# The last step of a fused attention and mixture-of-experts kernel, written out apart from its loop

## The chip, the core and the metric

One core of a Trainium2 chip runs the whole program. The metric is device time in microseconds (us) of one execution; less is better. The engines are PE (TensorE, matrix products), DVE (VectorE), ACT (ScalarE), POOL (GpSimd) and SP (SyncE, which here only issues DMAs). Each engine works through its own list of instructions in order, and semaphores are the only thing that holds one engine back for another.

## What is computed

Two layers run over `x` of 16 batches of 512 tokens with 128 features, each with a residual: linear attention with a gate, then a feed-forward layer in which every token goes through a shared part and through 2 of 8 routed experts. Only the end of the second layer matters here:

```python
routed = jnp.zeros_like(xf).at[dispatch.reshape(-1)].add(contrib.reshape(-1, h))
shared = jax.nn.silu(x @ sg) * (x @ su) @ sd
return shared + SCALE * routed.reshape(b, s, h)
...
x = x + _layernorm(_L0_ffn_ref(_layernorm(x, axis=-1), ...), axis=-1)
```

## The kernel before

Three stages follow each other. The first does attention for all 16 batches and the shared part for the first 8 of them, whose results stay in SBUF (`shared`). The second runs the 8 experts and scatters their rows to `routed_y` in DRAM. The third, which the change is about, does the shared part for the other 8 batches and finishes all 16.

The third stage has 8 steps (`HB`), numbered g = 0 to 7 here. Each step finishes two batches, one of either kind: KEPT (batch g, shared part already in SBUF) and FRESH (batch g + 8, shared part computed in this step). Steps 0 and 1 are written out, steps 2 to 7 are one loop on each engine (`Fori(2, HB)`), and what step 7 leaves over is written out behind the loop.

A step has 8 units (`CS`), c = 0 to 7, each one slice of 128 hidden features. A unit passes from engine to engine: PE does the gate and up products (L2013 to L2015, three products each, since values are split in a high and a low part), ACT takes the silu into `gated` (L1636), DVE multiplies by the up product into `hid` (L1832), ACT rounds it to `h_hi` (L1629), and the rest `h_lo` is subtracted by DVE (L1840) or, in units 3, 5 and 7 (`POOLS`), by POOL (L1720). PE sums it up three units later (`shared_down`). After unit 7's down product ACT copies the sum to `y_t` (L1629) and PE turns it into rows (L2042).

Finishing a batch is a chain over three engines: DVE adds the two routed rows, weighted by `wts`, to the shared part (`mix_first` L1851, then `mix_second` L1861, four instructions of 128x128 each, into `z`); ACT sums the squares (`squares_of` L1655, four instructions, each followed by a read of the accumulator); DVE scales the sums (`variance` L1868); POOL raises them to the power -1/2 (`powers` L1713); DVE multiplies, adds the residual and writes `fin` (`final` L1875, four instructions); SP stores `fin` (L1530). SP loads the routed rows of a batch (L1524, 512 KB) as soon as the batch of the same kind before it has passed `mix_second`; its list alternates loads and stores. In a loop step, this work stands between the units: KEPT 7 is mixed beside units 6 and 7, and FRESH 6 beside units 3 and 4. FRESH 7 is mixed, squared, scaled and stored behind the loop, since its shared part comes only out of unit 7.

"KEPT 7" below means the KEPT batch of step 7, "silu 7" the silu of unit 7 of step 7. The step's helper functions, as they stand, are these.

## Time and profile before

| what | us |
|---|---|
| median of 3 runs | 697.59 |
| lowest and highest run | 694.45, 699.68 |
| the profiled execution | 696.02 |
| its span in the profile | 694.1 |

The span is the part that the profiler records, from the first instruction to the last; the profiled execution's own time is 1.9 us more. All times of day below are us from the span's start. A row of a timeline gives start, duration, engine, line, operation, written and read tiles, and, in square brackets, how long the engine had been idle before it and whose end let it go. Consecutive rows of DVE and ACT overlap by some 0.1 us, since a duration runs to the end of the write.

### The profile page before, as it was taken

To read this page: it belongs to the slowest core of one execution; us is meant where nothing else is said; L and a number is where in the kernel's file an instruction comes from. 1 tells how busy PE (TensorE), PEld (TensorE's weight loads), DVE (VectorE), ACT (ScalarE), POOL (GpSimd) and SP (SyncE) were. 2 spreads that over 40 slices of the span, in tenths; PEclk is the share of its full clock that TensorE was granted. 3 is DMA by queue.
4 is the path that set the end of the run, shared out by engine and by line. 5 is a ranking of instruction groups with operands and counts; after the bars stand their busy time and mean duration, and the time that the engine had idled before them with its cause. 6 is when DMAs were issued, how large, how long until landed. Compare 5 with 4: busy or idle time off the path is not lost.

```text
span 694.1 us, 14017 instructions
## 1 busy us (share of the span) xinstructions
PE 633.3 (91%) x3268; PEld 494.4 (71%) x3268; DVE 546.5 (79%) x1885; ACT 479.4 (69%) x1175; POOL 415.8 (60%) x378
## 2 busy tenths in 40 slices
PE   3679999999999999988399999999999899999990
PEld 1456777777777777755288888888888677777760
DVE  4659998888898988896167787778776499999993
ACT  2878888888888888753266676667666466666661
POOL 3427887777777778888315666766766533333331
PEclk9989999999999999999699999999999999999996
DMA  6812212222226000000122322332210222222221
GB/s 183 343 47 93 66 65 74 73 72 76 72 73 226 10 7 9 9 6 4 43 74 90 97 78 90 106 97 80 83 46 27 87 77 91 91 91 91 91 92 45
DMA packets 29909, 55.16 MB, mean 79 GB/s; under 512 B 6380, under 2 KB 13564, under 8 KB 29868
## 3 DMA queue, kind: packets, MB, share of 16 engines
q1 hardware_dynamic: 23212, 44.13, 19.3%
q0 software_dynamic: 6656, 10.57, 4.4%
q8 instruction: 16, 0.26, 0.2%
q14 instruction: 25, 0.20, 0.1%
HBM read 26.17 MB, written 31.78 MB: 83 GB/s over the span
## 4 chain that ended last, share of the span: by engine, by line
PE 37%; DVE 4%; issue 4%; ACT 2%; POOL 2%; DVEq 1%; DMA 0%; POOLq 0%; ACTq 0%
PE bank L1946 8%; PE bank L1947 8%; PE bank L1948 8%; PE bank L2013 3%; PE bank L2015 3%; PE bank L2014 3%; DVE z L1861 2%; PE bank L1941 1%; PE bank L1981 1%; DVE hid L1832 1%; ACT t_squares L1655 1%; POOL routed_y L1396 1%; DVE z L1851 1%; ACT y_t L1629 1%; PE bank L2042 0%
## 5 line engine op out<-in xcount | busy, mean ns | idle before, releaser
L414 POOL DMA_INDIRECT slot_x<-a_wide,a_slot_now x128 | 130.4, 1019 | 37.5 <-issue 37.0
L1396 POOL DMA_INDIRECT routed_y<-y_rows,dest x80 | 90.6, 1132 | 22.5 <-issue 17.9
L1576 ACT ACTIVATE gated<-bank 128x512 f32<-128x512 f32 (+1 forms) x96 | 50.6, 528 | 60.0 <-PE bank L1948 58.2
L1760 DVE TENSOR_TENSOR hid<-gated,bank 128x512 f32<-128x512 f32 (+1 forms) x96 | 57.2, 596 | 40.4 <-PE bank L1948 30.6
L1946 PE MATMUL bank<-xf_hi,xf_lo 128*128 128x512 f32 (+1 forms) x192 | 71.2, 371 | 1.4 <-DVE xf_lo L1751 1.4
L1693 POOL TENSOR_TENSOR h_lo<-hid,h_hi 128x512 fp32r<-128x512 f32 (+1 forms) x32 | 32.6, 1019 | 66.4 <-ACT h_hi L1583 63.3
L1720 POOL TENSOR_TENSOR h_lo<-hid,h_hi 128x512 fp32r<-128x512 f32 x24 | 33.6, 1399 | 63.3 <-ACT h_hi L1629 63.2
L1947 PE MATMUL bank<-xf_lo,xf_hi 128*128 128x512 f32 (+1 forms) x192 | 68.9, 359 | 0.0
L1948 PE MATMUL bank<-xf_hi 128*128 128x512 f32 (+1 forms) x192 | 68.9, 359 | 0.0
L1636 ACT ACTIVATE gated<-bank 128x512 f32<-128x512 f32 x64 | 38.0, 594 | 38.0 <-PE bank L2015 37.8
L1111 PE MATMUL bank<-xf_hi,s_lo 128*128 (+1 forms) x128 | 58.2, 455 | 4.1 <-DVE a_wide L1000 2.8
L1583 ACT ACTIVATE h_hi<-hid 128x512 fp32r<-128x512 f32 (+1 forms) x96 | 53.1, 553 | 4.8 <-DVE hid L1760 4.6
L1832 DVE TENSOR_TENSOR hid<-gated,bank 128x512 f32<-128x512 f32 x64 | 43.1, 680 | 16.2 <-POOL h_lo L1720 9.4
L2013 PE MATMUL bank<-xf_hi,s_lo 128*128 (+1 forms) x128 | 51.3, 401 | 0.2 <-DVE hid L1832 0.2
L1113 PE MATMUL bank<-xf_hi,s_hi 128*128 (+1 forms) x128 | 51.3, 401 | 0.0
L1112 PE MATMUL bank<-xf_lo,s_hi 128*128 (+1 forms) x128 | 51.0, 398 | 0.0
L2015 PE MATMUL bank<-xf_hi,s_hi 128*128 (+1 forms) x128 | 50.6, 396 | 0.0
L2014 PE MATMUL bank<-xf_lo,s_hi 128*128 (+1 forms) x128 | 50.6, 396 | 0.0
L1000 DVE TENSOR_TENSOR a_wide<-a_wide,bank 128x512 f32<-128x512 f32 x64 | 43.9, 685 | 8.4 <-POOL a_h_lo L404 3.2
L1629 ACT ACTIVATE h_hi<-hid 128x512 fp32r<-128x512 f32 x64 | 40.0, 625 | 13.9 <-DVE hid L1832 13.6
L553 ACT ACTIVATE a_wide<-bank 128x512 f32<-128x512 f32 x64 | 39.0, 610 | 12.7 <-DVE a_wide L1000 9.2
L461 ACT ACTIVATE a_scratch<-bank 128x128 f32<-128x128 f32 x128 | 33.9, 289 | 16.2 <-PE bank L1235 16.2
(212 smaller groups left out, 1963.5 us busy)
## 6 DMA issues: line engine op xcount, KB each, us to landing
routed_y<-shared SPq DMA_DIRECT2D x16, 512.0 KB, 3.8
routed<-routed_y SPq DMA_DIRECT2D x16, 512.0 KB, 3.4
slot_x<-a_wide SPq DMA_DIRECT2D x10, 524.0 KB, 6.2
xg<-slot_x SPq DMA_DIRECT2D x16, 262.0 KB, 2.7
res<-x SPq DMA_DIRECT2D x16, 256.0 KB, 3.0
out<-fin SPq DMA_DIRECT2D x16, 256.0 KB, 2.0
slot_x<-a_wide,a_slot_now POOLq DMA_INDIRECT x128
raw<-rg SPq DMA_DIRECT2D x8, 256.0 KB
```

The costliest lines, as they stand in the source:

```text
L414: g.indirect_dma_start(out=slot_x, out_offset=bass.IndirectOffsetOnAxis(ap=slot_now[q][:, c:c + 1], axis=0), in_=row_of(xf[q], c % J), in_ ...
L1111: mm(dst, s_lo[:, wa:wa + P], a_hi, start=start, stop=False)
L1113: return mm(dst, s_hi[:, wa:wa + P], a_hi, start=False, stop=stop)
L1396: g.indirect_dma_start(out=routed_y, out_offset=bass.IndirectOffsetOnAxis(ap=dest[k][:, j:j + 1], axis=0), in_=y_rows[k % 2][:, j * H:(j + ...
L1583: nc.scalar.activation(h_hi[c % RING][:, 0:n], hid[c % 2][:, 0:n], ACT.Copy).then_inc(R["r_hhi"], 1)
L1760: v.tensor_tensor(hid[c % 2][:, 0:n], gated[c % 2][:, 0:n], up_ps[c % 2][:, 0:n], ALU.mult).then_inc(R["r_hid"], 1)
L1946: mm(dst, w_lo[q][:, wa:wa + P], a_hi, start=start, stop=False)
L1947: mm(dst, w_hi[q][:, wa:wa + P], a_lo, start=False, stop=False)
L1948: return mm(dst, w_hi[q][:, wa:wa + P], a_hi, start=False, stop=stop)
L2013: mm(dst, s_lo[:, wa:wa + P], a_hi, start=start, stop=False)
L2014: mm(dst, s_hi[:, wa:wa + P], a_lo, start=False, stop=False)
L2015: return mm(dst, s_hi[:, wa:wa + P], a_hi, start=False, stop=stop)
```

## The change

The loops of ACT, DVE and POOL end one step earlier (`Fori(2, HB - 1)`), and step 7 is written out on each of them (`closing_step`). PE's list is the same as before. In step 7:

- DVE does the last kept sums two units ahead: `final` of KEPT 6 moves from unit 5 to 4, `mix_first` of KEPT 7 from unit 6 to 5, `mix_second` from unit 7 to 6. `h_lo` of unit 7 moves from POOL to DVE.
- The routed rows of FRESH 7 are summed ahead of the shared part: ACT weights the first (`first_weighted`, four Identity instructions with a scale per partition, between high 5 and silu 7), DVE adds the second (`both_weighted`). When the shared rows are there, DVE only adds them, in two instructions of 128x256 (`last_sum`).
- ACT squares the first half of FRESH 7, DVE the second (`last_squares`, a multiplication with a sum over the row). POOL computes its three last powers apart. `final` of FRESH 7 (`last_final`) signals after each half, and SP stores two halves of 128 KB. `final` of KEPT 7 stands just ahead of it.
- In the set-up, three semaphores become parts of two others, with the counts waited for raised to match.

```diff
-                sp.wait_ge(S["setup_dve"], 10)
+                sp.wait_ge(S["setup_dve"], 11)
...
+                if isinstance(g, int) and g == HB - 1 and c == CS - 1:
+
+                    need(eng, Q["t_hlo_v"], HB * (CS - len(POOLS)) + 1)
+                elif c % CS in POOLS:
...
+                for half in range(2):
+                    sp.wait_ge(fin_done[FRESH], HB + half)
+                    sp.dma_start(out[ds(batch[FRESH](HB - 1), 1)].rearrange("b (p j) h -> p (b j h)", p=P)
+                                 [:, half * (N // 2):(half + 1) * (N // 2)],
+                                 fin[FRESH][:, half * (N // 2):(half + 1) * (N // 2)]).then_inc(stored[FRESH], 16)
...
+                def first_weighted():
+
+                    act.wait_ge(routed_in[FRESH], HB * 16)
+                    col = batch[FRESH](HB - 1) * K * J
+                    for j in range(J):
+                        o = nc.scalar.activation(routed_of(FRESH, j, 0), routed_of(FRESH, j, 0), ACT.Identity,
+                                                 bias=0.0, scale=wts[:, col + j:col + j + 1])
+                    o.then_inc(summed, 1)
...
+                        if c == CS - 3:
+                            squares_of(FRESH, g - 1)
+                        if c == CS - 2:
+                            first_weighted()
+                    shared_high(g, CS - 1)
+                    squares_of(KEPT, g)
+                    shared_y(g)
+                    act.wait_ge(z_done[FRESH], g + 1)
+                    for j in range(J // 2):
+                        o = nc.scalar.activation(tile_of(squares, j), tile_of(z[FRESH], j), ACT.Square,
+                                                 accum_out=ssq[FRESH][:, j:j + 1])
+                    o.then_inc(ssq_done[FRESH], 1)
...
+                for n, w in ((HB, FRESH), (HB + 1, KEPT), (HB + 2, FRESH)):
+                    powers(n, slice(w * J, w * J + J))
...
+                    variance(FRESH, g - 1).then_inc(Q["t_ve"], 1)
+                    shared_low(g, CS - 1)
+                    both_weighted()
+                    final(FRESH, g - 1, HB)
+                    variance(KEPT, g).then_inc(Q["t_ve"], 1)
+                    v.wait_ge(Q["t_yr_ps"], g + 1)
+                    v.wait_ge(summed, 2)
+                    v.wait_ge(fin_done[FRESH], g)
+                    last_sum(0).then_inc(z_done[FRESH], 1)
+                    last_sum(1).then_inc(z_done[FRESH], 1)
+                    last_squares()
...
+                    final(KEPT, g, HB + 1)
+                    last_final()
```

On ACT, the stretch from the squares of FRESH 6 to the end of the program reads before:

```order
L1655 ACTIVATE t_squares,ssq<-z 128x128 [waits t_z_done1]
L1655 ACTIVATE t_squares,ssq<-z 128x128 x3
L1632 REGISTER_ALU
L1636 ACTIVATE gated<-bank 128x512 [waits t_hid,t_gate]
L1629 ACTIVATE h_hi<-hid 128x512 [waits t_down,t_hid]
L1679 REGISTER_ALU
L1679 COMPARE_AND_BRANCH
L1629 ACTIVATE h_hi<-hid 128x512 [waits t_down,t_hid]
L1655 ACTIVATE t_squares,ssq<-z 128x128 [waits t_z_done0]
L1655 ACTIVATE t_squares,ssq<-z 128x128 x3
L1629 ACTIVATE y_t<-bank 128x512 [waits t_yr_ps,t_down]
L1655 ACTIVATE t_squares,ssq<-z 128x128 [waits t_z_done1]
```

and now:

```order
L1663 ACTIVATE t_squares,ssq<-z 128x128 [waits t_z_done1]
L1663 ACTIVATE t_squares,ssq<-z 128x128 x3
L1644 ACTIVATE gated<-bank 128x512 [waits t_hid,t_gate]
L1637 ACTIVATE h_hi<-hid 128x512 [waits t_down,t_hid]
L1690 ACTIVATE routed<-routed,wts 128x128 [waits t_routed_in1]
L1690 ACTIVATE routed<-routed,wts 128x128 x3
L1644 ACTIVATE gated<-bank 128x512 [waits t_hid,t_gate]
L1637 ACTIVATE h_hi<-hid 128x512 [waits t_down,t_hid] x2
L1663 ACTIVATE t_squares,ssq<-z 128x128 [waits t_z_done0]
L1663 ACTIVATE t_squares,ssq<-z 128x128 x3
L1637 ACTIVATE y_t<-bank 128x512 [waits t_yr_ps,t_down]
L1711 ACTIVATE t_squares,ssq<-z 128x128 [waits t_z_done1]
```

The squares moved ahead of silu 6 (the first `gated` row here), and ahead of silu 7 (the second) stand four new instructions on `routed` with a wait for its load (`t_routed_in1`).

On DVE, what stands behind the loop before (the names: `t_ssq0` and `t_ssq1` are the square sums of KEPT and FRESH, `t_rs` the powers, `t_yr_ps` the shared rows):

```order
L1868 TENSOR_SCALAR t_ve<-ssq 128x4 [waits t_ssq0]
L1868 TENSOR_SCALAR t_ve<-ssq 128x4 [waits t_ssq1]
L1875 SCALAR_TENSOR_TENSOR fin<-z,t_rs,res 128x128 [waits t_rs,t_stored1]
L1875 SCALAR_TENSOR_TENSOR fin<-z,t_rs,res 128x128 x3
L1851 SCALAR_TENSOR_TENSOR z<-routed,wts,bank 128x128 [waits t_fin1,t_yr_ps,t_routed_in1]
L1851 SCALAR_TENSOR_TENSOR z<-routed,wts,bank 128x128 x3
L1861 SCALAR_TENSOR_TENSOR z<-routed,wts,z 128x128 [waits t_z_first1]
L1861 SCALAR_TENSOR_TENSOR z<-routed,wts,z 128x128 x3
L1875 SCALAR_TENSOR_TENSOR fin<-z,t_rs,res 128x128 [waits t_rs,t_stored0]
L1875 SCALAR_TENSOR_TENSOR fin<-z,t_rs,res 128x128 x3
L1868 TENSOR_SCALAR t_ve<-ssq 128x4 [waits t_ssq1]
L1875 SCALAR_TENSOR_TENSOR fin<-z,t_rs,res 128x128 [waits t_rs,t_stored1]
```

and now, from hid 7 to the scaling of KEPT 7:

```order
L1870 TENSOR_TENSOR hid<-gated,bank 128x512 [waits t_hlo_g,t_up,t_silu]
L1878 TENSOR_TENSOR h_lo<-hid,h_hi 128x512 [waits t_down,t_hhi]
L1906 TENSOR_SCALAR t_ve<-ssq 128x4 [waits t_ssq1]
L1878 TENSOR_TENSOR h_lo<-hid,h_hi 128x512 [waits t_down,t_hhi]
L1962 SCALAR_TENSOR_TENSOR routed<-routed,wts 128x128 [waits t_summed]
L1962 SCALAR_TENSOR_TENSOR routed<-routed,wts 128x128 x3
L1913 SCALAR_TENSOR_TENSOR fin<-z,t_rs,res 128x128 [waits t_rs,t_stored1]
L1913 SCALAR_TENSOR_TENSOR fin<-z,t_rs,res 128x128 x3
L1906 TENSOR_SCALAR t_ve<-ssq 128x4 [waits t_ssq0]
```

The low part of unit 7, the second weighting and `final` of FRESH 6 now stand ahead of the wait for the shared rows. From the shared rows to the end it reads:

```order
L1972 TENSOR_TENSOR z<-routed,bank 128x256 [waits t_fin1,t_summed,t_yr_ps]
L1972 TENSOR_TENSOR z<-routed,bank 128x256
L1977 ISA t_squares,ssq<-z 128x128 [waits t_z_done1]
L1977 ISA ssq 128x1
L1977 ISA t_squares,ssq<-z 128x128
L1977 ISA ssq 128x1
L2024 TENSOR_SCALAR t_ve<-ssq 128x4 [waits t_ssq1]
L1913 SCALAR_TENSOR_TENSOR fin<-z,t_rs,res 128x128 [waits t_rs,t_stored0]
L1913 SCALAR_TENSOR_TENSOR fin<-z,t_rs,res 128x128 x3
L1987 SCALAR_TENSOR_TENSOR fin<-z,t_rs,res 128x128 [waits t_rs,t_stored1]
L1987 SCALAR_TENSOR_TENSOR fin<-z,t_rs,res 128x128 x3
```

Behind that wait there are two sums, two squares (the `ISA` rows, each with the read of its accumulator), the scaling and the two last `final`s, where there were two mixes of four.

## Rows read from the trace of the kernel before

**Rows 1.** The profile page, head line.
```profile
span 694.1 us, 14017 instructions
```
**Rows 2.** Timeline of DVE, steps 7 and end.
```profile
663.60 0.68 DVE L1840 TENSOR_TENSOR h_lo<-hid,h_hi 128x512 fp32r<-128x512 f32 x1
...
668.75 1.13 DVE L1861 SCALAR_TENSOR_TENSOR z<-routed,wts,z 128x128 f32<-128x128 f32 x4
...
674.15 0.67 DVE L1832 TENSOR_TENSOR hid<-gated,bank 128x512 f32<-128x512 f32 x1
...
675.35 2.16 DVE L1861 SCALAR_TENSOR_TENSOR z<-routed,wts,z 128x128 f32<-128x128 f32 x4
...
681.00 1.14 DVE L1875 SCALAR_TENSOR_TENSOR fin<-z,t_rs,res 128x128 f32<-128x128 f32 x4 [1.91 <-POOL t_rs L1713]
682.28 1.12 DVE L1851 SCALAR_TENSOR_TENSOR z<-routed,wts,bank 128x128 f32<-128x128 f32 x4
683.56 1.14 DVE L1861 SCALAR_TENSOR_TENSOR z<-routed,wts,z 128x128 f32<-128x128 f32 x4 [0.15 <-DVE z L1851]
...
686.04 0.17 DVE L1868 TENSOR_SCALAR t_ve<-ssq 128x4 f32<-128x4 f32 x1 [0.29 <-ACT t_squares L1655]
687.47 1.14 DVE L1875 SCALAR_TENSOR_TENSOR fin<-z,t_rs,res 128x128 f32<-128x128 f32 x4 [1.26 <-POOL t_rs L1713]
```
**Rows 3.** Timeline of POOL, steps 7 and end.
```profile
662.77 1.64 POOL L1713 TENSOR_TENSOR t_rs<-t_ve,mhalf 128x8 f32<-128x8 f32 x1 [3.31 <-DVE t_ve L1868]
...
671.61 1.69 POOL L1720 TENSOR_TENSOR h_lo<-hid,h_hi 128x512 fp32r<-128x512 f32 x1 [2.98 <-ACT h_hi L1629]
675.57 1.27 POOL L1720 TENSOR_TENSOR h_lo<-hid,h_hi 128x512 fp32r<-128x512 f32 x1 [2.27 <-ACT h_hi L1629]
679.18 1.64 POOL L1713 TENSOR_TENSOR t_rs<-t_ve,mhalf 128x8 f32<-128x8 f32 x1 [2.34 <-DVE t_ve L1868]
686.29 1.01 POOL L1713 TENSOR_TENSOR t_rs<-t_ve,mhalf 128x4 f32<-128x4 f32 x1 [5.48 <-DVE t_ve L1868]
```
**Rows 4.** Timeline of ACT, unit 7 of step 7 and end.
```profile
672.52 0.58 ACT L1636 ACTIVATE gated<-bank 128x512 f32<-128x512 f32 x1
673.00 0.62 ACT L1629 ACTIVATE h_hi<-hid 128x512 fp32r<-128x512 f32 x1
674.86 0.63 ACT L1629 ACTIVATE h_hi<-hid 128x512 fp32r<-128x512 f32 x1 [1.24 <-DVE hid L1832]
...
678.73 0.57 ACT L1629 ACTIVATE y_t<-bank 128x512 f32<-128x512 f32 x1
684.73 0.31 ACT L1655 ACTIVATE t_squares<-z 128x128 f32<-128x128 f32 x1 [5.43 <-DVE z L1861]
684.95 0.19 ACT L1655 ACTIVATION_READ_ACCUMULATOR t_squares<-z 128x1 f32 x1
```
**Rows 5.** Timeline of PE, its last products.
```profile
676.89 0.50 PE L2013 MATMUL bank<-h_hi,s_lo 128*128 128x512 f32 x1 [0.45 <-POOL h_lo L1720]
...
677.46 0.40 PE L2015 MATMUL bank<-h_hi,s_hi 128*128 128x512 f32 x1
679.36 0.66 PE L2042 MATMUL bank<-ident,y_t 128*128 128x128 f32 x4 [1.50 <-ACT y_t L1629]
```
**Rows 6.** Timeline of SP: the last load of routed rows.
```profile
669.91 0.33 SPq L1524 DMA_DIRECT2D routed<-routed_y  x1
```
**Rows 7.** DMA issues of the page: size of one, median us from issue to landing.
```profile
routed<-routed_y SPq DMA_DIRECT2D x16, 512.0 KB, 3.4
...
out<-fin SPq DMA_DIRECT2D x16, 256.0 KB, 2.0
```
**Rows 8.** DMA issues from 672 to 673 us: the store of KEPT 6.
```profile
out<-fin SPq DMA_DIRECT2D x1, 256.0 KB, 3.8
```
**Rows 9.** DMA queues of the page: packets, MB, share: the fetches of code.
```profile
q8 instruction: 16, 0.26, 0.2%
```
**Rows 10.** Operations of stages one and two, timeline of ACT, groups of DVE.
```profile
265.95 1.64 ACT L538 ACTIVATE a_xn<-res,a_nmr,a_rs 128x128 f32<-128x128 f32 x4
...
L1760 DVE TENSOR_TENSOR hid<-gated,bank 128x256 f32<-128x256 f32 x32 | 13.4, 419 | 5.8 <-POOL h_lo L1693 2.7 <-ACT gated L1576 1.6
...
L774 DVE CUSTOM_DVE_ANT_0 a_kvh<-a_kv,a_head_mask 128x128 f32<-128x128 f32 x16 | 4.6, 288 | 0.1
L774 DVE DVE_READ_ACCUMULATOR2_ANT a_kv_sum<- 128x1 f32 x16 | 1.3, 82 | 0.0
```

More of the change, by code:

```diff
@@ L1550, in _ @@
                 store(KEPT, HB - 1)
-                store(FRESH, HB - 1)
-                for w in range(2):
-                    sp.wait_ge(stored[w], 16 * HB)
+                for half in range(2):
[3 more added lines that the diff above has]
+                                 fin[FRESH][:, half * (N // 2):(half + 1) * (N // 2)]).then_inc(stored[FRESH], 16)
+                sp.wait_ge(stored[KEPT], 16 * HB)
+                sp.wait_ge(stored[FRESH], 16 * HB + 16)
             @block.scalar
@@ L1733, in _ @@
                 assert POOLS == (3, 5, 7)
[L1734 removed]
+                with g.Fori(2, HB - 1) as b:
                     powers(b)
@@ L1918, in _, with both_weighted @@
                 step(1, False, True)
-                with v.Fori(2, HB) as g:
-                    step(g, False, False)
-                variance(KEPT, HB - 1)
-                variance(FRESH, HB - 2).then_inc(Q["t_ve"], 1)
-                final(FRESH, HB - 2, HB)
-                mix_first(FRESH, HB - 1)
-                mix_second(FRESH, HB - 1)
-                final(KEPT, HB - 1, HB)
-                variance(FRESH, HB - 1).then_inc(Q["t_ve"], 1)
-                final(FRESH, HB - 1, HB + 1)
+                def both_weighted():
+                    v.wait_ge(summed, 1)
+                    col = batch[FRESH](HB - 1) * K * J + J
+                    for j in range(J):
+                        o = v.scalar_tensor_tensor(out=routed_of(FRESH, j, 0), in0=routed_of(FRESH, j, 1),
+                                                   scalar=wts[:, col + j:col + j + 1], in1=routed_of(FRESH, j, 0),
+                                                   op0=ALU.mult, op1=ALU.add)
+                    o.then_inc(summed, 1)
@@ new lines, in last_sum, with last_squares @@
+                def last_sum(half):
+                    js = slice(half * J // 2, (half + 1) * J // 2)
+                    mixed = routed[FRESH][:, :].rearrange("p (j k h) -> p j k h", k=K, h=H)[:, js, 0]
+                    rows3 = lambda t: t[:, :].rearrange("p (j h) -> p j h", h=H)[:, js]
+                    return v.tensor_tensor(rows3(z[FRESH]), mixed, rows3(sr_ps), ALU.add)
+                def last_squares():
+                    v.wait_ge(z_done[FRESH], HB + 1)
+                    for j in range(J // 2, J):
+                        o = v.tensor_tensor_reduce(out=tile_of(squares, j), in0=tile_of(z[FRESH], j),
+                                                   in1=tile_of(z[FRESH], j), scale=1.0, scalar=0.0, op0=ALU.mult,
+                                                   op1=ALU.add, accum_out=ssq[FRESH][:, j:j + 1])
+                    o.then_inc(ssq_done[FRESH], 1)
@@ new lines, in last_final @@
+                def last_final():
+                    v.wait_ge(Q["t_rs"], HB + 2)
+                    v.wait_ge(stored[FRESH], 16 * (HB - 1))
+                    alone(v)
+                    for j in range(J):
+                        o = v.scalar_tensor_tensor(out=tile_of(fin[FRESH], j), in0=tile_of(z[FRESH], j),
+                                                   scalar=rs[:, FRESH * J + j:FRESH * J + j + 1],
+                                                   in1=res[:, ds(batch[FRESH](HB - 1) * N + j * H, H)],
+                                                   op0=ALU.mult, op1=ALU.add)
+                        if j % (J // 2) == J // 2 - 1:
+                            o.then_inc(fin_done[FRESH], 1)
@@ new lines, in closing_step @@
+                def closing_step(g):
+                    for c in range(CS):
+                        shared_hidden(g, c)
+                        if c >= 1 and c - 1 not in POOLS:
+                            shared_low(g, c - 1)
+                        if c == 1:
+                            variance(KEPT, g - 1)
+                            variance(FRESH, g - 2).then_inc(Q["t_ve"], 1)
+                        if c == 3:
+                            final(FRESH, g - 2, g)
+                            mix_first(FRESH, g - 1)
+                        if c == 4:
+                            mix_second(FRESH, g - 1)
+                            final(KEPT, g - 1, g)
+                        if c == 5:
+                            mix_first(KEPT, g)
+                        if c == 6:
+                            mix_second(KEPT, g)
+                    variance(FRESH, g - 1).then_inc(Q["t_ve"], 1)
[9 more added lines that the diff above has]
+                    last_squares()
+                    v.wait_ge(ssq_done[FRESH], g + 2)
+                    v.tensor_scalar(ve[:, FRESH * J:(FRESH + 1) * J], ssq[FRESH][:, :], 1.0 / H, LN_EPS, ALU.mult,
+                                    ALU.add).then_inc(Q["t_ve"], 1)
+                    final(KEPT, g, HB + 1)
+                    last_final()
```

43 lines of the change are left out of this document (25 added, 18 removed).

## The prediction

> **What bounds the kernel now.** The order of reading was the page's head, then the timelines of the end, engine by engine, then the DMA issues. The span is 694.1 us [rows 1], the profiled execution 696.02, so 1.92 lie outside the span. The change touches step 7 and what follows it, so only those are worked out; steps 0 to 6 stay what they were. The reader is to see two stretches.
>
> Up to the shared rows, one unit hands on to the next: silu 7 on ACT at 672.52, hid 7 on DVE at 674.15, high 7 on ACT at 674.86 [rows 2, 4], the low part on POOL from 675.57 to 676.84 [rows 3], the last down product on PE from 676.89 to 677.86 [rows 5]. ACT could then copy the sum to `y_t`, but the squares of KEPT 7 stand ahead of it in its list, so the copy begins only at 678.73 [rows 4], and PE has the shared rows at 679.36 + 0.66 = 680.02 [rows 5].
>
> From there a chain runs through DVE, ACT and POOL one after another, with nothing beside it: `final` of FRESH 6 at 681.00, held by its power, the two mixes at 682.28 and 683.56, the squares from 684.73, the scaling at 686.04, the power at 686.29, the last `final` at 687.47, which ends at 688.61 [rows 2 to 4]. That is 8.59 us behind the shared rows. Then 694.10 - 688.61 = 5.49 us follow for the store, its landing and the program's end.
>
> **The change part by part: ahead of the shared rows.** (1) The kept sums. `final` of KEPT 6 (1.14 us, four instructions as at 681.00 [rows 2]; the next instruction can start after 1.05) moves ahead of hid 5, which so ends up to 1.05 later, and POOL's low part of unit 5 begins up to that much behind the 671.61 of before [rows 3]: it ends by 671.61 + 1.05 + 1.69 = 674.35. The down product of unit 5 waits for that, but the one of unit 6 comes no sooner than 676.9 by what follows, so this lies beside it. `mix_second` of KEPT 7 took 2.16 beside POOL's low part of unit 7, and the same four instructions for FRESH 6 took 1.13 with POOL idle [rows 2, 3]. Since unit 7's low part leaves POOL, I take 1.13. What stands ahead of it in DVE's list is the same work as stood ahead of hid 7, in another order, so it starts at hid 7's 674.15 [rows 2] and ends at 675.28.
>
> The Trainium skill (SBUF — State Buffer, section Who interferes with whom) says that a DVE instruction with two inputs in SBUF and a GpSimd instruction that reads SBUF exclude each other for a whole instruction. The 2.16 against 1.13 agrees.
>
> (2) The new wait on ACT. `first_weighted` needs the routed rows of FRESH 7. Their load is issued at 669.91, when `mix_second` of FRESH 6 (668.75 and 1.13) has ended [rows 2, 6], and this stays as it is. It lands 3.4 later [rows 7], at 673.31. ACT comes to the wait behind high 5, which ended at about 671.6, where POOL's part of that unit began [rows 3], and now ends 0.6 to 1.05 later. So ACT stands for 0.6 to 1.1 us, and silu 7, high 6 and high 7 are queued behind it, while DVE waits for them. The four Identity instructions have a form like those of stage one, 1.64 for four [rows 10]. The lower bound is the cadence of other 128x128 work on ACT, 0.22 from one square to its accumulator read [rows 4], so 0.9 for four; I take 1.64, whose operands are the nearest. Then silu 7 starts at 673.35 + 1.62 = 674.97, against 672.52: 2.45 later.
>
> (3) What that costs. Silu 7 ends at 675.55; hid 7 runs from 675.6 to 676.28, since DVE has been free since 675.28; high 7 from 676.32 to 676.95. Low 6 (from the end of high 6 at 676.1) and the scaling of FRESH 6 stand between. The low part of unit 7 on DVE (0.68, as the row at 663.60 [rows 2], against 1.27 on POOL) ends at 677.66. The down product takes 0.97 as before [rows 5] and ends at 678.7, 0.8 later than before. But ACT has done the squares of KEPT 7 meanwhile (`z` is there at 675.28, so from 676.9 to 678.0) and copies at once, at 678.75: the shared rows come at 680.06. So the stretch gains nothing (0.04 lost): moving the sums and the low part pays for the new wait. With the lower bound for the weighting it gains 0.7, and if the Identity cost 0.56 each it loses 0.6.
>
> (4) DVE has to be done with what now stands ahead of the shared rows: low 7 until 677.6, `both_weighted` 1.05, `final` of FRESH 6 1.14 (its power, 1.01 [rows 3], runs from 677.05), the scaling of KEPT 7. That ends at 679.95, 0.1 ahead of the shared rows. The cover is thin: whatever delays silu 7 delays this too, in step with the rows, but a slower sum here would be seen.
>
> **Behind the shared rows.** Two sums of 128x256 with one operand in PSUM, 0.42 each [rows 10], the second 0.34 behind the first: 0.09 + 0.34 + 0.42 from 680.06, to 680.91. DVE waits for its own result, 0.16 as between the mixes at 682.28 + 1.12 and 683.56 [rows 2]. Two products with a row sum, 0.288 + 0.082 each, as the same instruction takes in stage one [rows 10]: 0.74, to 681.81. ACT's two squares start when the first sum is done and take 0.6, so they are hidden. The scaling, 0.16 of wait and 0.17 [rows 2], to 682.14. The power, 0.08 to POOL and 1.01 [rows 3], to 683.23. The last `final`, 0.17 to DVE and 1.14 [rows 2], to 684.54. `final` of KEPT 7 lies beside the power (682.1 to 683.25). So the chain is 684.54 - 680.06 = 4.5 us in place of 8.59, a gain of 4.1.
>
> (5) The store in halves. A whole one lands after 2.0 [rows 7]. A half one can save nothing, or at most half of that, 1.0; two issues of 0.35 could also stand in line, but the first is issued 0.55 before the second. I take 0, since no row shows a 128 KB store. The set-up's counters cost nothing: each is raised by the same instruction, and the same instruction waits.
>
> Sum: -4.07 + 0.04 - 0, about -4.1. Against the profiled execution's own time this is 696.02 - 4.1 = 691.9. The median of the runs is 697.59, 1.6 above it; for a median of runs I forecast 697.59 - 4.1 = 693.5.
>
> **The rivals.** First, POOL's power is held up. `final` of KEPT 7 has two inputs in SBUF and now runs beside the last power, on which the end hangs. If the two shut each other out, `final` of KEPT 7 goes behind the power and the last `final` starts 1.05 later: a gain of 3.0, 694.6. Against it: the power at 662.77 took 1.64 with a DVE subtraction of two SBUF inputs (663.60, 0.68) inside it, and the power at 679.18 took 1.64 with DVE idle [rows 2, 3]. For it: the subtraction on POOL did stretch the mix. The skill's rule cited above, taken whole, makes this the outcome; on the power, the rows disagree with it.
>
> Second, the load lands late. `final` of KEPT 6 ends about 1.1 earlier, so its store enters the queue while the load is still moving. Before, that store took 3.8 us instead of 2.0, since it stood behind the load [rows 7, 8]. If the load paid these 1.8 instead, silu 7 and all behind it would be 1.8 later: a gain of 2.3, 695.3. Against it: one queue, in which the load comes first.
>
> Third, slower than before: code. ACT and DVE now leave their loops a step earlier and run some 30 and 45 rows of new code while units hang on them, where before they left with only the tail to do. Code comes by DMA, in 16 pieces of 16 KB over the whole run [rows 9]. If a piece comes only when it is wanted, each costs about a landing, 2.0 [rows 7]; three in a row on the handing-on of silu, hid and high make 6.0, and the result is 6.0 - 4.1 = 1.9 slower, 699.5. It decides from 4.1 us of such stalls on. Against it: ACT left its loop just before high 7 at 674.86, and that began 0.04 after hid 7 ended (674.15 + 0.67) [rows 2, 4], so leaving cost nothing there.
>
> The Trainium skill (Runtime: NRT & Kernel Launch, section Instruction fetch mechanics) says that prefetch is sequential and a taken branch out of the two loaded pages stalls; falling out of a loop is no such branch, and no run here shows the price.
>
> **How the numbers follow.** The forecast has 0.66, the held-up power 0.13, the late load 0.14, the code stalls 0.04, and 0.03 is left for what I haven't named. The bounds above give gains from 2.3 (late load) to 5.8 (cheap weighting 0.7, store halved 1.0), so 691.8 to 695.3 against the median; the three runs of before spread by 2.1 up and 3.1 down, and with 1.5 for that either way the range is 690.3 to 696.8. A measurement of this kernel can tell about 1% (7 us) from no change. No case gains 7, so faster by that much comes only with the spread of the runs: 0.11. Slower by 7 needs still longer stalls: 0.02. Within 1%: 0.87.
>
> **What would show it.** Right: the shared rows (the four products that turn `y_t`) within 0.5 of 680; ACT idle 0.6 to 1.1 ahead of the weighting; silu 7 at about 675; 4.5 from the rows to the end of the last `final`; the last power at about 1.0. The step on ACT is wrong if silu 7 comes by 674 or after 676; the rival of the power is right if the last power takes over 1.5 or `final` of KEPT 7 starts behind it; the code rival if ACT or DVE show idle time that no engine released. The whole is wrong if the last `final` ends before 683 or after 687.

## The result, and the profile after

The changed kernel took 692.11 us (median of 15 runs, 689.56 to 698.8), the kernel before 697.15 on the same chips (15 runs, 693.08 to 702.06). The ratio is 0.9932 with a 95% interval of 0.9904 to 0.9959, so the change gains 4.7 us, between 2.9 and 6.7. The forecast was a gain of 4.1.

The profiled execution took 689.61 us. The head of its page, beside [rows 1]:

```profile
span 687.7 us, 13955 instructions
```

The span is 6.4 us shorter than in [rows 1], but not all of that belongs to the change. The last instruction whose surroundings are the same in both kernels is DVE's multiplication `hid` of unit 4 in step 7 ("hid 4"). It starts at 668.16 before and at 664.60 after, so 3.56 us of the difference lie ahead of it. A small piece of these belongs to the change all the same. To see it, take ACT's copy of the sum of step 5 to `y_t`, before:

```profile
645.66 0.58 ACT L1629 ACTIVATE y_t<-bank 128x512 f32<-128x512 f32 x1
```

and after:

```profile
642.43 0.58 ACT L1637 ACTIVATE y_t<-bank 128x512 f32<-128x512 f32 x1
```

From this copy to hid 4 it takes 22.50 before and 22.17 after. In the other profiles of this study it is 22.49 in the one kernel whose step 7 still lies in the loop, and 22.16 to 22.20 in the eleven in which it is written out. So 0.33 us come with the written-out step ahead of hid 4, and 3.23 lie ahead of everything that the change touches in step 7. The largest piece of that, 2.3 us, arises in stage one. Here is the stretch from 44 to 50 us of the kernel before (the columns are the stretch, its length, the busy time of PE, its weight loads, DVE, ACT and POOL, the granted TensorE clock, the DMA share and GB/s):

```profile
44.00:50.00 6.00, 6.00 (x25) 5.23 (x26) 2.63 (x14) 3.99 (x12) 0.00 (x0) 0.50 0.01 3
```

and of the changed kernel:

```profile
44.00:50.00 6.00, 5.64 (x33) 4.16 (x34) 5.01 (x25) 5.21 (x16) 0.82 (x1) 1.00 0.06 12
```

PE was granted 0.50 there before (the lower level, 1.2 GHz) and 1.00 after (2.4 GHz), and did 25 products before against 33 after. That is chance of the execution: over the twelve profiles of kernels that have the change or a variant of it, hid 4 starts anywhere from 664.60 to 674.00, with a mean of 669.06; in the two profiles without it, at 668.16 and 669.73. All that follows is therefore counted from the start of hid 4.

| us from the start of hid 4 | before | after | forecast |
|---|---|---|---|
| silu 7 starts | 4.36 | 6.71 | 6.81 |
| hid 7 starts | 5.99 | 7.67 | 7.44 |
| low 7 ends | 8.68 | 9.73 | 9.50 |
| last down product ends | 9.70 | 11.44 | 10.54 |
| shared rows end | 11.86 | 13.23 | 11.90 |
| last `final` ends | 20.45 | 17.29 | 16.38 |
| span ends | 25.94 | 23.10 | 21.9 |

In this execution the tail behind hid 4 gained 2.84 us, not 4.1; with the 0.33 ahead of hid 4 the profile shows 3.17. The rows came 1.37 later than before (the forecast was 0.04), and from them to the end of the last `final` it took 4.06 (forecast 4.48, before 8.59).

The timeline of DVE in the changed kernel, beside [rows 2]:

```profile
668.50 2.19 DVE L1889 SCALAR_TENSOR_TENSOR z<-routed,wts,shared 128x128 f32<-128x128 f32 x4
670.62 0.68 DVE L1870 TENSOR_TENSOR hid<-gated,bank 128x512 f32<-128x512 f32 x1
671.22 1.13 DVE L1899 SCALAR_TENSOR_TENSOR z<-routed,wts,z 128x128 f32<-128x128 f32 x4
672.27 0.68 DVE L1870 TENSOR_TENSOR hid<-gated,bank 128x512 f32<-128x512 f32 x1
...
677.87 0.75 DVE L1972 TENSOR_TENSOR z<-routed,bank 128x256 f32<-128x256 f32 x2 [1.29 <-PE bank L2145]
678.66 0.29 DVE L1977 CUSTOM_DVE_ANT_0 t_squares<-z 128x128 f32<-128x128 f32 x1
...
679.21 0.17 DVE L2024 TENSOR_SCALAR t_ve<-ssq 128x4 f32<-128x4 f32 x1
679.36 1.14 DVE L1913 SCALAR_TENSOR_TENSOR fin<-z,t_rs,res 128x128 f32<-128x128 f32 x4
680.75 1.14 DVE L1987 SCALAR_TENSOR_TENSOR fin<-z,t_rs,res 128x128 f32<-128x128 f32 x4 [0.25 <-POOL t_rs L1748]
```

The second `hid` row is unit 7. No idle time stands in front of it: DVE came straight from `mix_second` of KEPT 7. The first row, `mix_first` of KEPT 7, took 2.19, where four instructions of the same form take 1.13 in the third row. In the kernel before it had taken 1.58:

```profile
672.65 1.58 DVE L1851 SCALAR_TENSOR_TENSOR z<-routed,wts,shared 128x128 f32<-128x128 f32 x4
```

Its company is the first row of POOL's timeline, beside [rows 3]:

```profile
668.73 1.29 POOL L1755 TENSOR_TENSOR h_lo<-hid,h_hi 128x512 fp32r<-128x512 f32 x1 [3.42 <-ACT h_hi L1637]
673.71 1.49 POOL L1748 TENSOR_TENSOR t_rs<-t_ve,mhalf 128x4 f32<-128x4 f32 x1 [3.68 <-DVE t_ve L1906]
676.67 1.01 POOL L1748 TENSOR_TENSOR t_rs<-t_ve,mhalf 128x4 f32<-128x4 f32 x1 [1.47 <-DVE t_ve L1906]
679.46 1.12 POOL L1748 TENSOR_TENSOR t_rs<-t_ve,mhalf 128x4 f32<-128x4 f32 x1 [1.78 <-DVE t_ve L2024]
```

No semaphore stands between this mix and this subtraction, so semaphores are not the only thing that holds one engine back for another here.

ACT's new wait and its four weightings, beside [rows 4]:

```profile
670.13 1.28 ACT L1690 ACTIVATE routed<-routed,wts 128x128 f32<-128x128 f32 x4 [1.48 <-DMA routed<-routed_y]
671.31 0.57 ACT L1644 ACTIVATE gated<-bank 128x512 f32<-128x512 f32 x1
...
676.07 0.60 ACT L1637 ACTIVATE y_t<-bank 128x512 f32<-128x512 f32 x1 [1.29 <-PE bank L2118]
```

ACT idles 1.48 for the load. The DMA issues from 662 to 668 us have this load, with the time to its landing (3.4 in [rows 7]):

```profile
routed<-routed_y SPq DMA_DIRECT2D x1, 512.0 KB, 3.7
```

The copy to `y_t` is now held by PE, not by squares, as forecast. PE's last products, beside [rows 5], show what was not forecast:

```profile
673.60 0.50 PE L2116 MATMUL bank<-h_hi,s_lo 128*128 128x512 f32 x1 [2.42 <-DVE h_lo L1878]
673.94 0.40 PE L2117 MATMUL bank<-h_lo,s_hi 128*128 128x512 f32 x1
674.18 0.49 PE L2118 MATMUL bank<-h_hi,s_hi 128*128 128x512 f32 x1
674.46 0.72 PE L2116 MATMUL bank<-h_hi,s_lo 128*128 128x512 f32 x1
...
676.72 1.11 PE L2145 MATMUL bank<-ident,y_t 128*128 128x128 f32 x4 [0.69 <-ACT y_t L1637]
```

and the granted clock, in the column after POOL's, over the same stretch:

```profile
673.60:674.50 0.90, 0.90 (x4) 0.60 (x4) 0.88 (x3) 0.90 (x8) 0.80 (x1) 0.91 0.00 0
674.50:676.10 1.60, 1.53 (x4) 0.72 (x3) 1.60 (x7) 0.30 (x3) 0.70 (x1) 0.50 0.00 0
676.70:677.90 1.20, 1.11 (x4) 0.71 (x4) 0.03 (x1) 0.00 (x0) 0.97 (x1) 0.50 0.44 166
```

PE stood idle for 2.42 us ahead of the down product of unit 6 (0.99 before). Soon after it went back to work, its clock fell from 1.00 to 0.50, and the last down product took 1.58 in place of 0.97, the row products 1.11 in place of 0.66.

### The profile page after: what moved, and what is told of

Read it like the earlier page. It is cut to its first block and busy times, and to the rows that moved or that the text cites. A ratio compares the mean times of both kernels' runs of the same rounds, so it can differ in the third digit from the quotient of the medians.

```text
span 687.7 us, 13955 instructions
## 1 busy us (share of the span) xinstructions
PE 631.8 (92%) x3268; PEld 493.3 (72%) x3268; DVE 546.0 (79%) x1888; ACT 479.3 (70%) x1175; POOL 415.4 (60%) x378
## 5 line engine op out<-in xcount | busy, mean ns | idle before, releaser
L1396 POOL DMA_INDIRECT routed_y<-y_rows,dest x80 | 91.1, 1139 | 22.5 <-issue 17.9
L1755 POOL TENSOR_TENSOR h_lo<-hid,h_hi 128x512 fp32r<-128x512 f32 x23 | 32.0, 1390 | 61.4 <-ACT h_hi L1637 61.3
L1870 DVE TENSOR_TENSOR hid<-gated,bank 128x512 f32<-128x512 f32 x64 | 43.0, 679 | 16.1 <-POOL h_lo L1755 9.4
```

The costliest lines, as they stand in the source:

```text
L1396: g.indirect_dma_start(out=routed_y, out_offset=bass.IndirectOffsetOnAxis(ap=dest[k][:, j:j + 1], axis=0), in_=y_rows[k % 2][:, j * H:(j + ...
```

## The experiments

Each kernel is the changed one with the edit shown, unless said otherwise.

**Is the set-up's part nothing?** The kernel before, with the set-up's counters of the change alone.

```diff
-                sp.wait_ge(S["setup_dve"], 10)
+                sp.wait_ge(S["setup_dve"], 11)
...
-                act.wait_ge(S["bo_centred"], 1)
+                act.wait_ge(S["setup_dve"], 10)
```

> The kernel before with the set-up counters of the change and nothing else. Two theories on the 3.55 us by which the changed kernel's trace reaches hid 4 of step 7 sooner than the trace of before (664.60 against 668.16): they come from the set-up edits, then this run reaches hid 4 at about 664.6 and the ratio is near 0.995; or they are spread between executions, from stretches at half TensorE clock in stage one, then hid 4 lies anywhere from 664 to 670, the ratio interval holds 1, and the tail is that of before: 11.9 us from hid 4 to the shared rows, 20.4 to the end of the last final, 25.9 to the end of the span. I expect the second.

It took 697.68 us (10 runs), a ratio of 1.0003 (0.9969 to 1.0036) to the kernel before. The tail is that of before: rows at 11.86, last `final` until 20.46, span end at 25.97. So no cost of the set-up is seen; the interval leaves room for 2.2 us less or 2.5 us more. The tail repeats the one of before to 0.03 us while hid 4 starts 1.57 later, which supports the split above.

**Is it PE's idle time that costs the clock?** Six products into a spare bank keep PE busy after the down product of unit 5; their result is used by nobody.

```diff
                     shared_down(HB - 1, c)
+                    if c == CS - LAG:
+                        last = batch[FRESH](HB - 1)
+                        for k in range(2):
+                            shared_product(bank[7][:, :], k * P, xf_hi[:, last * N:(last + 1) * N],
+                                           xf_lo[:, last * N:(last + 1) * N], True, True)
```

> The changed kernel with six more products of 128x512 on PE behind the down product of unit 5, into a bank that nobody reads, so that PE idles about 1.0 us instead of 2.4 ahead of the down product of unit 6. If the idle time is what lowered the granted clock, unit 7's three down products take about 1.0 us instead of 1.6, the four row products 0.66 instead of 1.11, and the shared rows come about 1.0 us sooner, at 12.2 us behind hid 4 of step 7 instead of 13.2; the last final ends at 16.3 instead of 17.3. If the clock fell for another reason, they stay at 1.6 and 1.1 and nothing moves, or the extra work delays unit 6.

PE's timeline in this run:

```profile
682.97 0.50 PE L2116 MATMUL bank<-h_hi,s_lo 128*128 128x512 f32 x1 [0.88 <-DVE h_lo L1878]
...
683.77 0.48 PE L2116 MATMUL bank<-h_hi,s_lo 128*128 128x512 f32 x1
...
685.41 0.66 PE L2145 MATMUL bank<-ident,y_t 128*128 128x128 f32 x4 [0.69 <-ACT y_t L1637]
```

The idle time is 0.88, the clock stays at 1.00, the last down product takes 0.95, and the rows come at 12.07, 1.16 sooner than in the changed kernel; the span ends at 22.00 behind hid 4, 1.10 sooner. This part of the loss is the clock. (The run as a whole took 697.89, since its hid 4 started only at 674.00.)

**What holds hid 7: the weighting, or the kept sums?** Three kernels: the weighting moved behind high 7; the kept sums in their old places, a unit later; and both.

```diff
-                        if c == CS - 2:
-                            first_weighted()
                     shared_high(g, CS - 1)
+                    first_weighted()
```

> The changed kernel with ACT's weighting of FRESH 7 behind high 7 instead of ahead of silu 7, so that silu 7 waits for no load. By the theory of the prediction (the wait on ACT sets hid 7) hid 7 starts up to 1.7 us sooner, at 6.0 to 6.7 us behind hid 4 instead of 7.7, and the shared rows come at about 11.8 instead of 13.2. By the rival (DVE's own list, with the kept sums ahead of hid 7, sets it) hid 7 stays at 7.6 to 7.7 and the rows at 13.2, and the last final ends within 0.3 of 17.3.

```diff
-                            final(KEPT, g - 1, g)
                         if c == 5:
-                            mix_first(KEPT, g)
+                            final(KEPT, g - 1, g)
                         if c == 6:
+                            mix_first(KEPT, g)
+                        if c == 7:
                             mix_second(KEPT, g)
```

> The changed kernel with the kept sums back in the places of before (final of KEPT 6 in unit 5, the mixes in units 6 and 7), the weighting still ahead of silu 7. By the theory that DVE's list sets hid 7, DVE is now free for it at 6.0 us behind hid 4 but has to wait for silu 7, whose weighting waits for the load: hid 7 starts at about 7.3, with some 1.3 us of idle time that ACT's silu ends, and the kept mix then follows it, so low 7 and the rows are no sooner, 12.7 to 13.5. If the weighting's wait costs nothing here, hid 7 starts at 6.0 and the rows come at 11.5.

> Both undone at once: the kept sums back in the places of before, and ACT's weighting behind high 7. By the theory that two limits stood one behind the other (DVE's list at 7.6, and silu 7 behind the load at about 7.2), each alone moves nothing, and both together do: hid 7 starts at 6.0 us behind hid 4, PE idles about 1.0 ahead of unit 6's down product and keeps its clock (row products 0.66), the shared rows come at 11.4 instead of 13.2, the last final ends at 15.5 instead of 17.3 and the span at 21.3 instead of 23.1. If only one of the two were a limit, e3 or e4 would have shown it; if hid 7 stays at 7, a third limit stands behind them.

| us from the start of hid 4 | hid 7 starts | PE idle ahead of unit 6's down product | rows end | span end |
|---|---|---|---|---|
| changed kernel | 7.67 | 2.42 | 13.23 | 23.10 |
| weighting late | 7.64 | 2.30 | 12.96 | 22.85 |
| kept sums back | 7.15 | 1.91 | 13.35 | 23.27 |
| both | 6.29 | 1.03 | 11.66 | 21.52 |

Each of these is a single profile. Two kernels further down (one store, one power more) have the changed kernel's lists up to the shared rows; their hid 7 starts at 7.64 in both, but their rows end at 12.69 and 13.14 in place of 13.23, because the clock fell later. So half a microsecond between the rows or the span ends of two such profiles shows nothing by itself. The changes of hid 7 and of "both" are larger than what these profiles differ by.

Late weighting alone moves hid 7 by 0.03, although silu 7 now starts at 4.50: DVE's list is full up to hid 7. With the kept sums back alone, the other limit shows. DVE's timeline in that run:

```profile
675.93 1.85 DVE L1889 SCALAR_TENSOR_TENSOR z<-routed,wts,shared 128x128 f32<-128x128 f32 x4
678.58 0.69 DVE L1870 TENSOR_TENSOR hid<-gated,bank 128x512 f32<-128x512 f32 x1 [0.79 <-ACT gated L1644]
```

Here hid 7 waits 0.79 for silu 7. Only with both gone does it come 1.38 sooner. PE's timeline of the run with both:

```profile
678.90 0.50 PE L2116 MATMUL bank<-h_hi,s_lo 128*128 128x512 f32 x1 [1.03 <-DVE h_lo L1877]
...
680.62 0.50 PE L2116 MATMUL bank<-h_hi,s_lo 128*128 128x512 f32 x1 [0.75 <-DVE h_lo L1877]
...
682.28 0.66 PE L2145 MATMUL bank<-ident,y_t 128*128 128x128 f32 x4 [0.69 <-ACT y_t L1637]
```

Idle times of 1.03 and 0.75 leave the clock up. So two limits lie on top of each other: the wait with the weighting on ACT, and the kept sums on DVE.

**Is low 7 better on POOL?** The low part of unit 7 put back there.

```diff
-                for c in POOLS[:-1]:
+                for c in POOLS:
                     shared_low(HB - 1, c)
```

> The changed kernel with the low part of unit 7 back on POOL. It takes 1.27 there and stands beside DVE's weighting of two SBUF inputs, so it ends at about 10.3 to 11 us behind hid 4 instead of 9.7, the shared rows come at about 13.8 instead of 13.2, and the weighting or the subtraction is stretched (over 1.5 instead of 1.13 and 1.27). If the port is no matter, both keep their times and the rows come 0.6 later only by the longer subtraction.

DVE's second weighting now runs beside it:

```profile
675.07 2.16 DVE L1959 SCALAR_TENSOR_TENSOR routed<-routed,wts 128x128 f32<-128x128 f32 x4
```

It takes 2.16 in place of 1.13, POOL's subtraction 1.34 in place of DVE's 0.69. Low 7 ends 0.66 later (10.39) and so do the rows (13.89); the span end comes 0.33 later (23.43). Moving low 7 to DVE was worth 0.66 at low 7 itself; what of that reaches the end is within what single profiles of the same lists differ by.

**Do the halves of the store gain anything?** One store of 256 KB.

```diff
-                for half in range(2):
-                    sp.wait_ge(fin_done[FRESH], HB + half)
...
+                sp.wait_ge(fin_done[FRESH], HB + 1)
+                sp.dma_start(out[ds(batch[FRESH](HB - 1), 1)].rearrange("b (p j) h -> p (b j h)", p=P),
+                             fin[FRESH][:, :]).then_inc(stored[FRESH], 16)
```

> The changed kernel with one store of 256 KB at the end in place of two halves. The changed kernel ends 5.81 us behind its last final, before 5.49. If the second half's place behind the first in SP's list costs more than the smaller transfer saves, one store ends at 5.5 and the span at 22.8 behind hid 4 instead of 23.1. If the halves help, it ends later than 23.1. The prediction said that the halves change nothing.

From the end of the last `final` to the span end it takes 5.86; the changed kernel takes 5.81, the kernel before 5.49. A half lands after 1.7, as the DMA issues from 678 us of the changed kernel show, against 2.0 for a whole store:

```profile
out<-fin SPq DMA_DIRECT2D x2, 128.0 KB, 1.7
```

So the landing is quicker and the end is not: something else holds it.

The span ended at 22.60 here, 0.50 sooner than in the changed kernel, but that is not the store: the rows had come 0.54 sooner, at 12.69, with the same lists up to there. PE's last products in this run show why, the last down product taking 1.11 in place of 1.58 ahead of the slow row products:

```profile
677.57 0.48 PE L2114 MATMUL bank<-h_hi,s_lo 128*128 128x512 f32 x1
...
678.13 0.55 PE L2116 MATMUL bank<-h_hi,s_hi 128*128 128x512 f32 x1
679.37 1.12 PE L2143 MATMUL bank<-ident,y_t 128*128 128x128 f32 x4 [0.69 <-ACT y_t L1635]
```

**Units first.** Kept sums back, the second of them behind low 7, the weighting behind high 7, and `y_t` copied ahead of the squares of KEPT 7.

```diff
-                        if c == CS - 2:
-                            first_weighted()
                     shared_high(g, CS - 1)
+                    first_weighted()
+                    shared_y(g)
                     squares_of(KEPT, g)
-                    shared_y(g)
...
                     shared_low(g, CS - 1)
+                    mix_second(KEPT, g)
                     both_weighted()
```

> As e5, and the second kept mix behind the low part of unit 7, ACT's copy of the shared sum ahead of the squares of KEPT 7. What hangs on PE then goes first on both engines. Hid 7 at 6.0, low 7 done by 8.1, the shared rows at 10.4; then DVE's own list is late (kept mix, both weightings, final of FRESH 6 until 11.3), so the last sum starts at 11.3 to 11.5 and waits for nothing. Last final ends at 15.4, span at 21.2: 1.9 us less than the changed kernel, 4.8 less than before, a ratio of about 0.993. If the rows set the sum here too, it would start at 10.5 and the span end at 20.3.

It took 694.82 (10 runs, before 699.59), a ratio of 0.9936 (0.99 to 0.9972). The rows come at 10.71, 2.52 sooner than in the changed kernel, but the last sum starts only at 11.64: DVE's own list is the bound, as it comes to it from the scaling of KEPT 7 at 11.58. The span ends at 21.55, no sooner than with "both" above (21.52).

**What sets the end?** The last line of the program is a common end, where the profile shows a `DRAIN` on every engine and then the semaphores on which all of them stop. In the kernel before, the source view of this line reads (duration in ns, then the start):

```profile
L1408 POOLq DRAIN  x1: 7664/7664/7664, 686.3 to 686.3; - x1
...
L1408 SPq DRAIN  x1: 7/7/7, 690.9 to 690.9; - x1
```

and in the changed kernel:

```profile
L1408 POOLq DRAIN  x1: 7774/7774/7774, 679.4 to 679.4; - x1
...
L1408 SPq DRAIN  x1: 7/7/7, 683.9 to 683.9; - x1
```

POOL's starts with its last power and lasts 7.7 and 7.8 us. SP has all stores landed 3.2 and 3.8 us ahead of the span's end and then waits. From this came the theory that the end hangs on the start of POOL's last power, not on the last `final` or its store. Four kernels test it. First, one more power at the end of POOL's list, its result unused:

```diff
+                g.wait_ge(fin_done[FRESH], HB + 1)
+                g.tensor_tensor(rs[:, KEPT * J:KEPT * J + J], ve[:, KEPT * J:KEPT * J + J],
+                                mhalf[:, KEPT * J:KEPT * J + J], ALU.pow).then_inc(Q["t_rs"], 1)
```

> One more 128x4 power is put at the end of POOL's list, behind the first half of the last final; its result is used by nobody, so it only lengthens POOL's list. Times from the start of hid 4 of step 7. If the program's end hangs on POOL (span end some 8.25 behind the start of POOL's last power in all runs so far), the added power starts at about 16.8 and the span ends at 25.0, two us later than the changed kernel's 23.1. If it hangs on the last store (5.8 behind the last final's end), the span end stays at 23.1.

```profile
683.13 1.01 POOL L1779 TENSOR_TENSOR t_rs<-t_ve,mhalf 128x4 f32<-128x4 f32 x1 [1.39 <-DVE fin L1990]
```

The added power starts at 17.27, and the span ends at 25.44, 2.34 later than in the changed kernel, although the last `final` ends at 17.20. Second, the last power taken off POOL; it is computed as a reciprocal on DVE and a square root on ACT, whose table is loaded ahead:

```diff
-                for n, w in ((HB, FRESH), (HB + 1, KEPT), (HB + 2, FRESH)):
+                for n, w in ((HB, FRESH), (HB + 1, KEPT)):
...
+                    v.reciprocal(ve[:, FRESH * J:(FRESH + 1) * J],
+                                 ve[:, FRESH * J:(FRESH + 1) * J]).then_inc(Q["t_ve"], 1)
...
+                    nc.scalar.activation(rs[:, FRESH * J:(FRESH + 1) * J], ve[:, FRESH * J:(FRESH + 1) * J],
+                                         ACT.Sqrt).then_inc(Q["t_ones"], 1)
```

> The last of POOL's three closing powers is taken off POOL: DVE writes the reciprocal of the variance and ACT takes its square root (its table loaded ahead by a dummy square root behind the copy of y), so POOL's last work is the power of KEPT 7, which started at 12.1 behind hid 4 of step 7 in the changed kernel. If the end hangs on POOL: the span ends at 12.1 + 8.25 = 20.3 to 20.5, 2.6 to 2.8 sooner than the changed kernel, although the last final stays at about 16.1 to 17.3. If it hangs on the store: the span end stays within 0.3 of 23.1.

It took 691.03 (4 runs, before 699.59), ratio 0.9892 (0.9846 to 0.9939). POOL's last power starts at 11.54 and the span ends at 19.35. The last `final` ended at 15.53, against the 16.1 to 17.3 expected. The reason is ahead of the edit. DVE's mix of KEPT 7 in this run:

```profile
673.35 1.14 DVE L1893 SCALAR_TENSOR_TENSOR z<-routed,wts,shared 128x128 f32<-128x128 f32 x4
```

and POOL's low part of unit 5:

```profile
673.58 2.05 POOL L1759 TENSOR_TENSOR h_lo<-hid,h_hi 128x512 fp32r<-128x512 f32 x1 [3.42 <-ACT h_hi L1637]
```

They start 0.23 apart, as in the changed kernel's profile, but this time POOL was held up and DVE was not: PE idled 1.26 ahead of the down product of unit 6, the clock stayed up, and the rows came at 11.57 instead of 13.23. Third, "units first" with the same edit:

```diff
+                    mix_second(KEPT, g)
                     both_weighted()
...
+                for n, w in ((HB, FRESH), (HB + 1, KEPT)):
```

> The order of units_first (kept sums in their old places, the second of them behind low 7, y copied ahead of the squares of KEPT 7) together with the last power on DVE and ACT. The power of KEPT 7 started at 11.65 behind hid 4 in units_first, so by the theory that POOL sets the end the span ends at 11.65 + 8.25 = 19.9, 1.6 less than units_first and 3.2 less than the changed kernel: a ratio of about 0.988 to 0.990 to the kernel before. By the theory that the store sets it, the span end stays at units_first's 21.55 and the ratio at its 0.994.

It took 694.19 (6 runs, before 699.59), ratio 0.9893 (0.9841 to 0.9944). POOL's last power starts at 11.66, the span ends at 19.47; the last `final` ended at 15.87, 0.22 later than in "units first", and the span still ended 2.08 sooner. Last, the power of KEPT 7 taken off POOL as well, in the same way:

```diff
-                for n, w in ((HB, FRESH), (HB + 1, KEPT)):
+                for n, w in ((HB, FRESH),):
```

> units_act, and the power of KEPT 7 too taken off POOL (reciprocal on DVE, square root on ACT behind the last squares), so that POOL's last work is the power of FRESH 6, at 7.7 behind hid 4 of step 7; POOL's own end would then come at 7.7 + 7.8 = 15.5, ahead of SP, which in units_act had its last store landed and was done at 17.8. If POOL set the end in all runs so far, the end now goes over to the store: the span ends at 17.9 to 18.4 in place of 19.5, some 1.3 sooner than units_act. If the end is a fixed stretch behind the last store, or behind something else than POOL's last work, it stays at 19.5 or comes later by the 0.2 of the added reciprocal.

The same source view for this kernel:

```profile
L1408 POOLq DRAIN  x1: 8149/8149/8149, 675.4 to 675.4; - x1
...
L1408 SPq DRAIN  x1: 7/7/7, 685.7 to 685.7; - x1
```

It took 690.38 (6 runs, before 697.55), ratio 0.9897 (0.9855 to 0.9938). POOL is done at about 683.5, SP only at 685.7, and the span ends at 685.9: now the last store sets the end. SP's wait at the common end is 0.2 us, where it was 3.8.

| us from the start of hid 4 | POOL's last power starts | last `final` ends | SP done | span end | span end behind that power |
|---|---|---|---|---|---|
| before | 18.13 | 20.45 | 22.7 | 25.94 | 7.81 |
| changed kernel | 14.86 | 17.29 | 19.3 | 23.10 | 8.24 |
| one power more | 17.27 | 17.20 | 19.1 | 25.44 | 8.17 |
| last power off POOL | 11.54 | 15.53 | 17.5 | 19.35 | 7.81 |
| units first, the same | 11.66 | 15.87 | 17.9 | 19.47 | 7.81 |
| both late powers off | 7.72 | 15.90 | 17.9 | 18.15 | 10.43 |

In five rows the end follows POOL by 7.8 to 8.2, while the last `final` lies 3.6 to 8.2 ahead of it. In the sixth it follows SP. The last kernel's tail is 7.8 us shorter than that of before and 4.95 shorter than the changed kernel's. That it beats the changed kernel is read from these tails; the two ratios to the kernel before (0.9897 and 0.9932) have intervals that overlap.

## Why the prediction was right, point by point

The time and the sign were right: 4.1 us forecast, 4.7 (2.9 to 6.7) measured. That the two lie so close is in part luck: the profile shows 3.17, of which 0.33 come from a place where the prediction has nothing, and one term of its sum was 1.33 too small. Of its signs of being right two failed: on the clock of the kernel before (hid 4 at 668.16) the rows came at 681.39, not within 0.5 of 680, and ACT idled 1.48, not 0.6 to 1.1. The others held: silu 7 at 674.87, 4.06 from the rows to the end of the last `final`, 1.12 for the last power. The steps, by their own numbers:

- **(1) The kept sums: half right.** `mix_second` of KEPT 7 took the 1.13 forecast. But "the same work as stood ahead of hid 7, in another order" failed: the other order put `mix_first` wholly beside POOL's low part of unit 5, and it took 2.19 in place of 1.58. So DVE was not free ahead of hid 7, which came 0.23 later than forecast, held by DVE's list; silu 7 alone would have held it nearly as long (7.15 with the kept sums back, against 7.67).
- **(2) The wait on ACT: right in its sum.** ACT idled 1.48 (forecast 0.6 to 1.1), since the load took 3.7 from its issue, not 3.4. The weighting took 1.28, not 1.64: the row chosen for it has two operands per partition, this one has a single one. The Trainium skill (ScalarE: Activation LUTs, section What ACT_TABLE_LOAD costs) prices each such operand at about 93 ns; the difference of 0.36 for four instructions agrees. The two misses cancel: silu 7 started at 6.71 against 6.81.
- **(3) What that costs: this term was mis-sized.** "The down product takes 0.97 as before" is the step that failed. It took 1.58 and the row products 1.11 for 0.66, since PE's idle time of 2.42 was followed by the lower clock. By the prediction's own times PE would have been idle some 1.6 us there (low 5 done by 674.35, a down product of 0.97, the next not before 676.9), and it put no price on that. The rows came 1.33 later than forecast: 0.23 from hid 7, 0.61 and 0.45 from the clock, 0.04 left over. The products that kept PE busy gave 1.16 of it back.
- **(4) DVE's cover: right.** What stands ahead of the shared rows ended 1.29 before them, since the rows were late. In "units first" the thin cover was gone, and DVE's list was the bound, as the step said could be.
- **Behind the rows: right, 0.42 better.** The sums, the squares and the scaling were done 0.53 sooner than worked out, since the accumulator read lies beside the next square and the waits for a result of DVE's own were 0.04, not 0.16; the power took 0.11 more. `final` of KEPT 7 lay beside the power, as forecast.
- **(5) The store: right in its number, wrong in its reason.** The halves gained 0. But the 5.49 behind the last `final` is not "the store, its landing and the program's end": POOL's queue, from the start of the last power, set it. The number carried over only because the change left the start of the last power and the end of the last `final` 2.3 to 2.4 apart. Counted by what sets the end, the last power started 3.27 sooner (14.86 for 18.13) and the end came 0.43 later behind it (8.24 for 7.81), which is the 2.84.

These terms make up the tail: 4.07 - 1.33 + 0.42 - 0.32 (the stretch behind the last `final`, 5.81 for 5.49) = 2.84, as in the profile. (The prediction's sum takes its 0.04 twice: 8.59 - 4.48 is 4.11, and the 4.07 has the 0.04 in it.) With the 0.33 ahead of hid 4 that is 3.17, within the runs' 2.9 to 6.7 and below their 4.7. One possible reason is seen in the run with the last power off POOL: with the same lists up to there, its rows came 1.66 sooner, since DVE and POOL met the other way round. From there, with the changed kernel's 4.06 and 5.81, the tail would end at 21.44, a gain of 4.5 (an estimate from these rows). Seven profiles have these lists up to that meeting; DVE was held up in six and POOL in this one. How the fifteen runs divide was not measured, so what lies between the 3.17 of one profile and the 4.7 of the runs stays open.

The rivals. The held-up power: the last one took 1.12 beside `final` of KEPT 7, which was not held up, against 1.01 alone; the power of FRESH 6 took 1.49 beside DVE's subtraction and weighting, so company costs a power up to half its time, but the two do not shut each other out. The late load: it paid 0.3, not 1.8, as under (2). The code stalls: neither ACT nor DVE shows idle time in step 7 that no engine and no load ended. (The rival's 16 pieces leave out a second queue of code, q14, for which the page of before counts 25 packets.)

## What to carry to other kernels

Before the end of a program is shortened, look at what each engine still does at its common end: here an engine whose last result had long been used set it, and taking two small powers off POOL was worth 3.4 us (the tails of "units first" and of the last kernel, 21.55 and 18.15) where halving a store was worth nothing. When work is moved out of an engine's way, the idle time that the move opens on PE has a price of its own, and the new neighbour of each moved instruction has to be looked up as well as the one that it leaves. And count from an instruction whose surroundings are the same in both kernels: half of the difference of these two spans (3.23 of 6.4 us) lay ahead of all that the change touches in step 7.

## What the runs showed of the hardware

- POOL's `DRAIN` at the program's end lasts 7.66 to 8.15 us from the start of its last power, in all fourteen profiles of this study. It ends some 6.6 us behind the end of that power, whether the power took 1.01, 1.12 or 1.49. A `DRAIN` of POOL between two stages (at 337.8 in the kernel before) took 1.38, so not each one is that long. What it does in the 6.6 us no run here shows.
- Where PE was idle for 1.91 to 2.42 us ahead of the down product of unit 6, its granted clock fell from 1.00 to 0.50 around the last two down products, and the row products took 1.11 to 1.12 (six profiles). The moment differed, from 9.7 to 10.6 behind hid 4. Where the idle time there was 0.88 to 1.26, the clock stayed at 1.00 and the row products took 0.66 (eight profiles); in the kernel before, one of them, another 1.50 of idle time directly ahead of the row products did not change that.
- A DVE mix of four instructions and a POOL subtraction that starts 0.22 to 0.24 behind it end in one of two ways: the mix takes 2.16 to 2.19 and POOL 1.29 to 1.53 (six profiles), or the mix takes 1.14 and POOL 2.05 (one).
